# VectorE adds the last group's two final pairs, the turn of the maxima moves ahead of the value products, and fillers run in LN2

## The diff under test

VectorE adds pairs 6 and 7 of the last group (key tiles 12 to 15) into two pair slots that are free by then; TensorE multiplies each by ones, in place of four `direct_sums`. At kt 14 of groups 0 to 2, `turn_max` comes right after the fourth score, then the value products (`narrow`) and then the maxima; before, `narrow` came after the third score, and `turn_max` behind it. The `key_sums` due at kt 14 go behind the second score of kt 15 (in the last group they stay behind `narrow`). In LN2, TensorE runs 18 matmuls of 256 columns on weights that it has already, before the wait for the first two tiles of `h2`; their result isn't used.

```diff
--- before.py
+++ after.py
@@ -95,6 +95,8 @@
+FILLERS = 18
 EARLY = 4
@@ -131,6 +133,8 @@
 HEADS = range(HG)
 
 LAST_PAIRS = (0, 2, 4, 5)
+
+FINAL_PAIRS = {6: 0, 7: 1}
 FIRST_DIRECT = 2
 
 
@@ -166,6 +170,8 @@
 
 def pair_slot(s, p):
 
+    if s == LAST and p in FINAL_PAIRS:
+        return FINAL_PAIRS[p]
     return p % 4 if s < LAST else LAST_PAIRS.index(p)
 
 
@@ -306,6 +312,7 @@
 
         mx_full, mx_free, m16_done = sem("mx_full"), sem("mx_free"), sem("m16_done")
         s_full, exp_done, values_done, sums_done = sem("s_full"), sem("exp_done"), sem("values_done"), sem("sums_done")
+        final_pairs, slot_summed = sem("final_pairs"), sem("slot_summed")
         pool_pairs, pairs_joined = sem("pool_pairs"), [sem(f"pairs_joined{n}") for n in range(len(JOINED[0]))]
         o_copied, den_copied, rec_done, norm_done = sem("o_copied"), sem("den_copied"), sem("rec_done"), sem("norm_done")
         den_spread, rec_stored, rec_loaded, den_turned, rec_spread, rec_turned = sem("den_spread"), sem("rec_stored"), sem("rec_loaded"), sem("den_turned"), sem("rec_spread"), sem("rec_turned")
@@ -526,6 +533,7 @@
             load_w2(0)
             sp.wait_ge(values_done, NKT * NG)
             sp.wait_ge(*pair_added(LAST, LAST_PAIRS[-1], HG - 1))
+            sp.wait_ge(final_pairs, HG * len(FINAL_PAIRS))
             for n in range(1, 4):
                 load_w1(n)
                 load_w2(n)
@@ -773,30 +781,42 @@
                     pe.wait_ge(den_copied, s)
                 if p in JOINED[s].values():
                     pe.wait_ge(*joined(s, p))
+                elif s == LAST and p in FINAL_PAIRS:
+                    pe.wait_ge(final_pairs, HG * (list(FINAL_PAIRS).index(p) + 1))
                 else:
                     pe.wait_ge(*pair_added(s, p, HG - 1))
                 for j in range(HG):
                     last = nc.tensor.matmul(den_ps[j * HD:(j + 1) * HD, :], ones[:, :], pair[pair_slot(s, p)][:, j, :],
-                                            start=(s < LAST and p == first), stop=(s < LAST and p == final))
-                if s < LAST:
+                                            start=(s < LAST and p == first), stop=(p == (final if s < LAST else PAIRS - 1)))
+                if s < LAST or p == PAIRS - 1:
                     last.then_inc(sums_done, 1)
+                elif p == 2:
+                    last.then_inc(slot_summed, 1)
 
             def direct_sums(kt):
 
                 if kt == FIRST_DIRECT:
                     pe.wait_ge(den_copied, LAST)
                 for j in range(HG):
-                    last = nc.tensor.matmul(den_ps[j * HD:(j + 1) * HD, :], ones[:, :], prob[kt % RING][:, j, :],
-                                            start=(kt == FIRST_DIRECT), stop=(kt == NKT - 1))
-                if kt == NKT - 1:
-                    last.then_inc(sums_done, 1)
+                    nc.tensor.matmul(den_ps[j * HD:(j + 1) * HD, :], ones[:, :], prob[kt % RING][:, j, :],
+                                    start=(kt == FIRST_DIRECT), stop=False)
 
             def values_last(kt):
 
                 pe.wait_ge(exp_done, HG * (NKT * LAST + kt + 1))
-                if not paired(LAST, kt // 2):
+                if not paired(LAST, kt // 2) and kt // 2 not in FINAL_PAIRS:
                     direct_sums(kt)
                 values(LAST, kt)
+
+            def step_sums(s, kt):
+
+                if s >= 1:
+                    for p in SUMS_AT[s - 1]:
+                        if SUMS_AT[s - 1][p] == NKT + kt:
+                            key_sums(s - 1, p)
+                for p in SUMS_AT[s]:
+                    if SUMS_AT[s][p] == kt:
+                        key_sums(s, p)
 
             def narrow(s, kt):
 
@@ -809,13 +829,8 @@
                         values_last(n)
                     elif n >= 0:
                         values(s, n)
-                if s >= 1:
-                    for p in SUMS_AT[s - 1]:
-                        if SUMS_AT[s - 1][p] == NKT + kt:
-                            key_sums(s - 1, p)
-                for p in SUMS_AT[s]:
-                    if SUMS_AT[s][p] == kt:
-                        key_sums(s, p)
+                if kt != TURN_AT:
+                    step_sums(s, kt)
 
             def proj(k, g):
 
@@ -834,6 +849,7 @@
                 for kt in range(NKT):
                     todo = maxima_in_step(s, kt)
                     turning = s + 1 < NG and kt == TURN_AT
+                    behind_turn = s + 1 < NG and kt == TURN_AT + 1
                     for j in range(HG):
                         part_j = todo[len(todo) * j // HG:len(todo) * (j + 1) // HG] if not turning else todo if j == HG - 1 else []
                         behind = turning or kt % 2 == 0 and j in (1, 2)
@@ -841,15 +857,20 @@
                             for m in part_j:
                                 maximum(*m)
                         score(s, kt, j)
+                        if turning and j == HG - 1:
+                            turn_max(s + 1)
+                            narrow(s, kt)
+                        if behind_turn and j == 1:
+                            step_sums(s, TURN_AT)
                         if behind:
                             for m in part_j:
                                 maximum(*m)
-                        if s < LAST and j == 2 and kt % 2 == 0:
+                        if s < LAST and j == 2 and kt % 2 == 0 and not turning:
                             narrow(s, kt)
                         if s == LAST and j == 0 and kt % 2 == 1:
                             narrow(s, kt - 1)
-                        if turning and j == 2:
-                            turn_max(s + 1)
+                            if kt - 1 == TURN_AT:
+                                step_sums(s, kt - 1)
 
             def turn_den():
 
@@ -882,7 +903,9 @@
 
             values_last(NKT - 2)
             key_sums(LAST, LAST_PAIRS[-1])
+            key_sums(LAST, PAIRS - 2)
             values_last(NKT - 1)
+            key_sums(LAST, PAIRS - 1)
 
             def fc1(f, half=None):
 
@@ -921,6 +944,8 @@
                 if f == 0:
                     pe.wait_ge(w1_lo_done, 1)
                     pe.wait_ge(norm_done, LAST + TT)
+                    for n in range(FILLERS):
+                        nc.tensor.matmul(f_bank(f)[:, 0:CH // 2], w1_hi[0][:, 0, 0:P], w1_hi[0][:, 0, 0:CH // 2], start=True, stop=True)
                     pe.wait_ge(h2_done, 2)
                 if f >= 2:
                     pe.wait_ge(x1_done, f - 1)
@@ -1334,6 +1359,20 @@
                     if s == LAST:
                         for work in late.get(kt, ()):
                             work()
+
+            def add_final(p, j):
+
+                if p == PAIRS - 2 and j == 0:
+                    dve.wait_ge(*joined(LAST, 2))
+                elif j == 0:
+                    dve.wait_ge(slot_summed, 1)
+                dve.wait_ge(exp_done, HG * (NKT * LAST + 2 * p + 1) + j + 1)
+                nc.vector.tensor_tensor(pair[pair_slot(LAST, p)][:, j, :], prob[2 * p % RING][:, j, :], prob[(2 * p + 1) % RING][:, j, :],
+                                        ALU.add).then_inc(final_pairs, 1)
+
+            for p in FINAL_PAIRS:
+                for j in range(HG):
+                    add_final(p, j)
 
             def normalise_a(k):
                 tok = slice(k * P, (k + 1) * P)
```

## What the kernel has to compute

```python
h = modulate(_layernorm(x, ln1_w, ln1_b), msa_shift, msa_scale)
qkv = h @ qkv_w + qkv_b
q, k, v = jnp.split(qkv, 3, axis=-1)          # each to (B, H, L, HD)
scores = jnp.einsum('bhqd,bhkd->bhqk', q, k) / jnp.sqrt(jnp.float32(HD))
attn = jax.nn.softmax(scores, axis=-1)
a = jnp.einsum('bhqk,bhkd->bhqd', attn, v)
a = a.transpose(0, 2, 1, 3).reshape(B, L, D) @ proj_w + proj_b
x = x + msa_gate[:, None, :] * a
h = modulate(_layernorm(x, ln2_w, ln2_b), mlp_shift, mlp_scale)
h = jax.nn.gelu(h @ fc1_w + fc1_b, approximate=True) @ fc2_w + fc2_b
x = x + mlp_gate[:, None, :] * h
```

## Where the time went without the edit

| what | value |
|---|---|
| device time, median of 3 runs (us) | 478.72 |
| profiled execution, its own time (us) | 478.57 |
| its span on the slowest core (us) | 476.6 |
| PE (TensorE matmul) busy | 463.8 us, 97% |
| DVE (VectorE) busy | 310.9 us, 65% |
| ACT (ScalarE) busy | 216.4 us, 45% |
| POOL (GpSimd) busy | 170.6 us, 36% |
| mean granted TensorE clock, slowest core (core 0) | 0.992 |
| mean granted TensorE clock, the other seven | 0.993 to 0.996 |
| chain of waits, share of PE | 88% |

### Profiler output for the unedited kernel

How to read it: one execution, slowest core, us unless ns; L and a number is a source line. 1 busy time by engine, 2 the same in 40 slices (tenths; PEclk the granted TensorE clock), 3 DMA queues, 4 the chain that set the end, 5 groups by cost and what they waited for, 6 DMA issues and landing times.

```text
span 476.6 us, 6616 instructions; the slowest of 8 cores (474.6 to 476.6 us)
## 1 busy us (share of the span) xinstructions
PE 463.8 (97%) x2454; PEld 304.8 (64%) x2454; DVE 310.9 (65%) x533; ACT 216.4 (45%) x386; POOL 170.6 (36%) x150
## 2 busy tenths in 40 slices
PE   8899999999999999999999999999999989999997
PEld 8667887687778555544554445543443788888885
DVE  4655658678757888775776768835951866636453
ACT  2445223223211466655666556667793383413210
POOL 1100000000000189884888578888890100000000
PEclk9899999999999999999999999999999989999999
DMA  7947796976044677654768304449142970000002
GB/s 204 304 162 241 198 303 207 276 245 164 0 132 134 110 170 154 145 129 95 155 142 180 79 1 93 109 90 261 49 90 88 315 238 0 0 1 0 1 1 88
DMA packets 28183, 63.78 MB, mean 134 GB/s; under 512 B 3496, under 2 KB 3560, under 8 KB 26872
## 3 DMA queue, kind: packets, MB, share of 16 engines
q1 hardware_dynamic: 26712, 52.88, 39.5%
q0 software_dynamic: 1440, 10.49, 10.8%
HBM read 40.93 MB, written 11.03 MB: 109 GB/s over the span
## 4 chain that ended last, share of the span: by engine, by line
PE 88%; DVE 5%; ACT 3%; DMA 2%; issue 1%; ACTq 0%; SPq 0%
PE bank L654 20%; PE bank L765 12%; PE bank L612 12%; PE bank L756 11%; PE bank L899 10%; PE bank L913 9%; PE bank L779 3%; DVE mpart L1170 3%; PE bank L824 2%; PE bank L595 2%; PE bank L576 2%; PE bank L789 2%; ACT prob L1040 2%; PE bank L715 1%; DMA x_in<-in_x 1%
## 5 line engine op out<-in xcount | busy, mean ns | idle before, releaser
L1170 DVE TENSOR_REDUCE mpart<-bank 128x1 f32<-128x512 f32 x256 | 160.7, 683 | 55.0 <-PE bank L612 54.6
L370 POOL TENSOR_TENSOR pair<-prob 128x512 f32<-128x512 f32 x112 | 149.5, 1395 | 78.0 <-ACT prob L1040 77.6
L1040 ACT ACTIVATE prob<-bank 128x512 f32<-128x512 f32 x256 | 132.6, 615 | 68.2 <-PE bank L756 66.4
L612 PE MATMUL bank<-ks,qs 96*128 96x512 f32 x256 | 107.8, 428 | 1.8 <-DVE mpart L1170 0.9
L756 PE MATMUL bank<-qs,ks 97*128 97x512 f32 x256 | 92.4, 408 | 1.6 <-ACT prob L1040 1.1
L612 PEld LDWEIGHTS bank<-ks,qs 96*128 96x128 f32 x256 | 47.7, 188 | 48.5 <-DVE mpart L1170 27.5
L756 PEld LDWEIGHTS bank<-qs,ks 97*128 97x128 f32 x256 | 47.6, 189 | 23.1 <-ACT prob L1040 11.9
L765 PE MATMUL bank<-prob,vs 128*32 128x512 f32 x512 | 62.2, 598 | 0.0
L552 POOL TENSOR_TENSOR rstd<-var_eps,minus_half 128x1 f32<-128x1 f32 x20 | 12.3, 615 | 130.0 <-DVE var_eps L1119 130.0
L1016 ACT ACTIVATE st<-bank,qkv_b 128x512 fp32r<-128x512 f32 x20 | 13.6, 688 | 44.8 <-PE bank L654 42.8
L765 PEld LDWEIGHTS bank<-prob,vs 128*32 128x32 f32 x512 | 13.8, 109 | 29.3 <-issue 16.2
(11 more groups left out here) (141 smaller groups left out, 626.3 us busy)
## 6 DMA issues: line engine op xcount, KB each, us to landing
ks<-k_dram SPq DMA_DIRECT2D x45, 256.0 KB, 5.8
pair<-pair POOLq DMA_DIRECT2D x10, 1024.0 KB, 7.5
w_raw<-in_fc_w SPq DMA_DIRECT2D x8, 1024.0 KB, 12.4
k_dram<-st SPq DMA_DIRECT2D x15, 512.0 KB, 5.5
ada<-in_ada_w SPq DMA_DIRECT2D x6, 1024.0 KB, 12.8
x_in<-in_x SPq DMA_DIRECT2D x8, 512.0 KB, 10.8
qs<-q_dram SPq DMA_DIRECT2D x12, 256.0 KB, 7.8
q_dram<-st SPq DMA_DIRECT2D x4, 512.0 KB, 6.5
```

What stands on the lines that cost most here:

```text
L370: engine.tensor_tensor(pair[pair_slot(s, p)][:, j, :], prob[2 * p % RING][:, j, :], prob[(2 * p + 1) % RING][:, j, :], ALU.add).then_inc(p ...
L612: nc.tensor.matmul(mx_ps[n % NBANK][:, :], qs[s % 3][0:STACK, j, q * P:(q + 1) * P], ks[s % 2][0:STACK, j, c * CH:(c + 1) * CH], start=Tru ...
L1040: nc.scalar.activation(prob[kt % RING][:, j, :], score_bank(HG * n + j)[:, :], ACT.Exp, scale=SCALE).then_inc(exp_done, 1)
L1170: nc.vector.tensor_reduce(mpart[:, jq, c:c + 1], mx_ps[n % NBANK][:, :], AX_X, ALU.max).then_inc(mx_free, 1)
```

## A guess before measuring

Where the change acts, TensorE was taken to set the time, except where it waits for VectorE. Gains of 2.4 + 1.7 + 1.7 = 5.8 us, about 5.4 trusted, gave 473.3 us, range 471.0 to 476.0.

## Timing with the edit

Change in run time: -0.63%.

The changed kernel takes 475.67 us (median; 475.31 to 476.51 us) against 478.55 us before. The ratio is 0.9937, 95% interval 0.9925 to 0.9949: 2.9 us, or 0.6%, faster. The forecast was 473.3 us, from 471.0 to 476.0 us, so about half of the forecast gain came. One of five executions of each kernel fell into a slower state of the chip, at 499.73 and 539.89 us, and the range and the ratio leave these two out. The changed kernel's profiled execution took 475.67 us.

What follows compares the result with a forecast made beforehand.

Steps and rivals of the forecast that it cites:

- The turns: At three group turns, maxima start about 0.9 us earlier and key sums fill TensorE's holes: 0.8 us each, 2.4 us.
- the shorter latency: The turn's own latency shrinks more than 0.9 us, but VectorE still waits for maxima behind the value products.
- Four direct sums become two sums of pairs: At the end of attention, one key tile's direct sums take 0.86 us; four sets become two, saving 1.7 us.
- TensorE would not wait for VectorE's adds: At attention's end, VectorE's last add ends near the last exponential plus 0.7 us, while TensorE still has value products.
- Fillers in LN2: In LN2, about 2 us of fillers in TensorE's idle 2.6 us keep the clock at 2.4 GHz, saving 1.7 us.
- The forecast's way to a slower kernel: Later key sums hold up GpSimd's pair slots; holes bring four more 1.7 us dips: 483.8 us; over 2% slower 0.02.

## Looking back

### Why the prediction was right in direction and half off in size

The change has three parts. Two paid nearly in full and one paid nothing, and that one is the main cause of the gap: reordering TensorE's work at the three turns between head groups gained 0.0 us where 2.4 us had been forecast. With that order alone put back, the kernel took 475.30 us against 475.67 us with it. The lengths that follow are of three stretches: a turn, from the value products of key tile 12 to those of the next group's first step; attention, from the first `mrow` (the maxima on their way into the query stack) to the last reciprocal of the denominators; and the rest, from there to the end. A turn takes 14.56 us before and 14.61 us after in two groups, and 12.43 and 12.35 us in the third.

1. **The turns, forecast 2.4 us, measured -0.04 us. This step failed.** The forecast read that VectorE stands idle for 2.96 us at a turn, that 0.9 us of that is a set of key sums, and that moving this set away would start the maxima 0.9 us sooner and fill holes of TensorE. With the sums moved and the turn left in its old place, there is a gain, 0.31 us a turn in two groups and 0.44 us in the third: 1.06 us in place of 2.4. Attention is then 208.7 us, 1.1 us less than in the full change, and the one run of it took 474.36 us. Two things ate the forecast gain:
   - The sums were not put into a free hole. In the two groups behind whose turn maxima follow, VectorE's reductions set the pace, 0.61 us each, over three banks. When TensorE began the sums, VectorE had 1.07 us of reductions left. The sums took 0.99 us, and from the start of the next maximum's product 0.54 us went by until VectorE could reduce it: 1.53 us, so VectorE stood still for 0.46 us. With the sums cut to 8 columns the hole vanished, and the turn was 0.55 us shorter. In the third group no maxima follow; there ScalarE stood still behind the moved sums, for 0.31 us.
   - Putting the turn ahead of the value products carried the fourth score ahead of them too, and this score waits for ScalarE to free its bank (scores and exponentials go at 0.5 us each there). The value products started 0.60 us later in each turn. VectorE's wait for the turn fell from 2.96 to 0.64 us, but nothing that set the time hung on it: VectorE's next work was the maxima, behind those same value products. With this edit alone, a turn is 0.35 us longer in two groups and 0.09 us in the third. The forecast gave the shorter latency no worth, which was right, and put its price at nothing, which was not.
2. **Four direct sums become two sums of pairs, forecast 1.7 us, measured 1.6 us. Right.** With the four direct sums put back alone, the kernel took 477.28 us, and attention 211.3 us, as before, against 209.8 us. TensorE runs back to back to the end of attention, so each of the two sets left out was 0.86 us won. That TensorE would not wait for VectorE's adds was also right. The last add ended 0.9 us behind the last exponential, where 0.7 us had been forecast, and TensorE wanted its pair 1.3 us later. What the forecast left out did no harm: beside GpSimd's own adds the first four took 5.18 us on the slowest core, against 2.69 us for the last four, but TensorE came to their pair about 2 us after they were done.
3. **Fillers in LN2, forecast 1.7 us, measured 1.6 us on a core that had the dip, 1.3 us in the kernel's time. Right.** Without the fillers the kernel took 476.98 us; five of eight cores fell to the lower clock there (one of them was granted 0.59 on average over four microseconds, against 1.00 on a core without the dip) and took 108.3 to 108.4 us for the rest, the other three 106.8 to 106.9 us. With the fillers all eight take 106.7 to 106.8 us. The time counts the slowest core, and a core without this dip can be the slowest through an earlier one: in the changed kernel's profile the granted clock falls once between 8 and 25 us on four of eight cores, and these reach the first `mrow` at 156.7 to 157.1 us, the others at 155.8 to 156.3 us.

So the terms were 1.6 + 1.6 - 0.0 = 3.2 us along a core that had both, and 2.9 us in the median time. The forecast's way to a slower kernel was that the later sums hold up GpSimd's pair slots and that holes with dips of the clock follow. The first half came: GpSimd waited 2.75 us behind the turn of group 0, for the key sums, where it had waited 1.50 us for an exponential. The second did not: the granted clock at the turns is 1.00 on all eight cores.

The Trainium skill, "TensorE: Matmul & The Clock Gate", section "What's actually happening", states that the window in which activity is judged is free-running and doesn't start anew with the kernel. By that rule the same idle stretch can trip the clock on some cores and not on others; the traces agree, with six of eight cores before the change and five of eight without fillers.

### What to carry to other kernels

- Idle time of an engine that works its queue in order is room only for work that ends before its consumer runs dry. Compare the moved work plus the time until the next result can be used (here 0.99 + 0.54 us) with what the consumer still has queued when the work begins (here 1.07 us), and look for the consumer's new idle time (0.46 us).
- Before you bring a result forward, look at what its reader does next. If that waits for something else, the earlier result is worth nothing, and all that moved ahead with it is a cost.
- When a change has parts, one run with each part taken back, and lengths between fixed landmarks on all cores, settle in tenths of a microsecond what the total time shows only to half a microsecond.

### What the runs showed of the hardware that was not expected

VectorE's add of two 128x512 float32 tiles took 0.68 us with GpSimd still and up to 1.77 us beside GpSimd's adds on two tiles of the same size, on the slowest core of the changed kernel. The view of that line gives shortest, median and longest in ns, then first and last start:

```profile
L1370 DVE TENSOR_TENSOR pair<-prob x8: 680/694/1767, 355.1 to 362.4; 128x512 f32<-128x512 f32 x8
```

The Trainium skill, "SBUF — State Buffer", section "SBUF: two separate sides", says that a VectorE operation with both inputs in SBUF and a GpSimd operation that reads SBUF lock each other out for a whole instruction. The trace agrees in kind: the longest add is 1.1 us over its own 0.68 us, which is less than the 1.28 us of one of GpSimd's adds (the median in that trace).

In LN2 an idle stretch of 2.6 us cost a core either about 1.5 us or nothing, and nothing in between: what follows the last reciprocal took 108.3 to 108.4 us or 106.8 to 106.9 us in both kernels without fillers. In the kernel with the direct sums back, one core was granted half the clock for longer early on. Its windows (length, busy and count by engine, granted clock, DMA) show 0.50 from 16 to 22 us; it reached attention at 158.7 us, the others at 155.7 to 156.6 us, and it was the slowest, by 2.1 us.

```profile
16.00:19.00 3.00, 2.57 (x12) 2.57 (x13) 1.85 (x5) 0.60 (x1) 0.78 (x1) 0.50 1.02 345
19.00:22.00 3.00, 3.00 (x16) 3.00 (x15) 2.08 (x4) 2.71 (x5) 0.00 (x0) 0.50 1.01 328
```
